# The skip product D xs: from a TensorE matmul to a VectorE operation on the product in PSUM

## The chip, the cores and the metric

One Trainium2 chip, one of its NeuronCores. A NeuronCore has five engines that run side by side and meet only at semaphores: TensorE (PE, with its weight loads as PEld), VectorE (DVE), ScalarE (ACT), GpSimd (POOL) and SyncE (SP), which issues DMAs here. The metric is the device time of one execution in microseconds; lower is better. Traces give the span from the first to the last instruction, and the granted TensorE clock as a share of its full speed.

## The reference

One block of a small model on `x` of 8 sequences x 512 tokens x 128 channels, all in fp32: a normalisation with a modulation per sequence, a selective-scan mixer, a gated residual, a second normalisation, and two routed experts beside a shared one. What the change touches is the last part of the mixer:

```python
xs = jax.nn.silu(xconv)                       # [b, t, d]
...
C = Cp @ W_C.T                                # linear in xs
# a scan over t with 16 states per channel; ssum is the sum of the states
_, ssum = jax.lax.scan(step, s0, (A_disc..., Bx...))
y = C * ssum + D_param * xs                   # D_param: one number per channel
return jnp.einsum('btd,ed->bte', y, W_out) * jax.nn.silu(z)
```

The result is multiplied by the gate `ga`, `x` is added, and the second half (normalise, modulate, choose an expert by the sign of one score, run three networks with a hidden width of 512, multiply by `gb`, add) follows.

## The kernel before

The layout is transposed: channels on the 128 partitions, a sequence's 512 tokens along the free axis. A tile of one sequence is 128x512 fp32, which fills one of the eight PSUM banks. `xs_all`, `zs_all` (silu of z) and `x_res` (x) hold all eight sequences in SBUF.

After a start in which all sequences are normalised, projected and convolved (to about 47 us), the loop over the sequences begins. Turn i of it runs the scan of sequence i; beside it, in the same turn, goes the mixing tail of sequence j = i - 1 and the last expert tiles of sequence f = i - 2. A turn has 32 places, and a table `AT` (with `MULT_AT`, `ADD_AT`) gives every step its place; each engine's queue is written out by hand in that order, and semaphores join the queues. Once the last scan is done, sequence 7's tail and the remaining expert tiles run with no scan beside them. I call a turn a stage, and stage i the one whose combine is that of sequence i - 1 (stages 1 to 7); the time behind the last scan is the tail.

One turn holds these parts:

- ACT makes the decay of one state into one of three PSUM banks (L557). DVE makes the scan of that state (L845), 16 per sequence, and the products b u for five of the eight pairs of states (L829). POOL makes the products of the other three pairs (L931), adds up the pairs of states (L951), folds the pair into `s_sum` (L958) and adds the last two states (L964, twice); `s_sum` of sequence i - 1 is complete in turn i.
- The tail of a sequence shares one PSUM bank, `misc`, and goes from engine to engine: PE makes C in `misc` (L385); DVE's `combine` waits for C and for `s_sum` and writes y = C * s_sum to SBUF (L860), behind the first two scans of the turn; PE's `out_projection` makes the projection in `misc` (L389, L390); DVE multiplies by the gate and silu(z), in place in `misc` (L864), and adds x to give `x2` (L871); PE centres it (L394), ACT squares (L616), PE averages (L402), ACT makes the reciprocal root (L620, L624), DVE normalises (L877), ACT modulates (L632), PE makes the gate's score (L407), DVE masks (L885), POOL subtracts (L971).
- PE's other work are the expert tiles, a pair of a hidden product (L422) and an output product (L434), with ACT's relu (L640) between them, and some products for later sequences (L370, L378).

Every fp32 product of 128x512 appears in the trace as two PE instructions, so "x2" is one product.

The skip term D xs is folded into the projection: W_out (C s_sum + D xs) = W_out (C s_sum) + (W_out D) xs. Early in the kernel POOL multiplies `w_out` by the column `d` once (L985, `w_skip`), and `out_projection` accumulates two products in the same bank: `w_skip` with `xs` (L389), then `w_out` with `y_sb` (L390). PE waits for y ahead of both, because until `combine` has read C, `misc` isn't free. POOL's `sum_pair` waits for y's semaphore before it writes `s_sum` again.

Of the kernel before, what the change touches and what calls it, by code (L numbers as in the profile page):

```python
# [8 lines left out]
ALU = mybir.AluOpType  # L9
ACT = mybir.ActivationFunctionType  # L10

BATCH, T, D = 8, 512, 128
# [50 lines left out]
def adaln_kernel(nc, x, xT, cols, conv_rows, wsq, wmod, wlow, w1, w2, ident, b_dram, outT):  # L63
    ctx = ExitStack()
    with ctx:
        def sb(name, shape, dt=FP32):
            return ctx.enter_context(nc.sbuf_tensor(name, shape, dt))

        def sem(name):
            return ctx.enter_context(nc.semaphore(name))  # L70
# [12 lines left out]
        mean_mat = sb("mean_mat", [128, 128])  # L83
        gate_diff = sb("gate_diff", [128, 1])
        gate_rep = sb("gate_rep", [128, 128])
        w_skip = sb("w_skip", [128, D])
        gb_inv = sb("gb_inv", [128, BATCH])
        gb_diag = sb("gb_diag", [128, BATCH, 128])
        m_dt = sb("m_dt", [128, D])
# [12 lines left out]
        def col(name, i=0, n=1):  # L102
            return cols_sb[:, COLS[name][0] + i:COLS[name][0] + i + n]

        w_xc, w_z, w_out = (wsq_sb[:, k * D:(k + 1) * D] for k in range(3))
# [5 lines left out]
        xs_all = sb("xs_all", [128, BATCH * T])  # L111
# [22 lines left out]
        s_sum = sb("s_sum", [128, T])  # L134
        y_sb = sb("y_sb", [128, T])
# [13 lines left out]
        net_out, misc = bank[:, 6, :], bank[:, 7, :]  # L149

        ld_cols, ld_wsq, ld_wmod, ld_wlow = sem("ld_cols"), sem("ld_wsq"), sem("ld_wmod"), sem("ld_wlow")
        ld_w1, ld_w2, ld_ident, ld_xT = sem("ld_w1"), sem("ld_w2"), sem("ld_ident"), sem("ld_xT")
        ld_conv, taps_set = sem("ld_conv"), sem("taps_set")
        ld_x = [sem(f"ld_x_{n}") for n in range(len(X_LOADS))]
        cen_set, skip_set, diag_set, consts_set, gate_sub, gate_set = sem("cen_set"), sem("skip_set"), sem("diag_set"), sem("consts_set"), sem("gate_sub"), sem("gate_set")
        cond_done, mod_mm, mod_step, mod_done = sem("cond_done"), sem("mod_mm"), sem("mod_step"), sem("mod_done")
        low_mm, low_done, a_exp_done, a_ready = sem("low_mm"), sem("low_done"), sem("a_exp_done"), sem("a_ready")

# [8 lines left out]
        u_done, u_copied, decay_done, scan_done = sem("u_done"), sem("u_copied"), sem("decay_done"), sem("scan_done")  # L167
        bu_dve, bu_pool, added, sum_done = sem("bu_dve"), sem("bu_pool"), sem("added"), sem("sum_done")
        sum_part = sem("sum_part")
        c_mm,  y_done, o_mm = sem("c_mm"), sem("y_done"), sem("o_mm")  # L170
        attn_done, x2_done, cen2_mm, sq2_done = sem("attn_done"), sem("x2_done"), sem("cen2_mm"), sem("sq2_done")
        var2_mm, ln2_done, rstd2_done = sem("var2_mm"), sem("ln2_done"), sem("rstd2_done")
        xn2_done, h2_done, gate_mm = sem("xn2_done"), sem("h2_done"), sem("gate_mm")
# [6 lines left out]
        def seq(tile, b):  # L180
            return tile[:, b * T:(b + 1) * T]
# [83 lines left out]
        def _(pe):  # L265
# [89 lines left out]
            pe.wait_ge(ld_w2, 16)  # L355
            pe.wait_ge(gate_set, 1)
            pe.wait_ge(cen_set, 2)
            pe.wait_ge(skip_set, 1)
            pe.wait_ge(diag_set, BATCH)
            pe.wait_ge(conv_done, 2 * (BATCH - PE_TAPS))  # L360
            pe.wait_ge(xs_done, BATCH)
# [24 lines left out]

            def out_projection(j):
                pe.wait_ge(y_done, j + 1)
                nc.tensor.matmul(misc, w_skip[:], seq(xs_all, j), start=True, stop=False)  # L389
                nc.tensor.matmul(misc, w_out, y_sb[:], start=False, stop=True).then_inc(o_mm, 1)  # L390

            def centre2(j):
                pe.wait_ge(x2_done, j + 1)
# [50 lines left out]
            def last_steps():  # L444

                j, f = LAST, LAST - 1
                expert_tile(f, EARLY_TILES)
                expert_tile(f, EARLY_TILES + 1)
                out_projection(j)
                expert_tile(f, EARLY_TILES + 2)  # L450
                centre2(j)
                expert_tile(f, EARLY_TILES + 3)
                variance2(j)
                for t in range(EARLY_TILES + 4, TILES - 1):
                    expert_tile(f, t)
                gate(j)
                expert_tile(f, TILES - 1)
                for t in range(TILES):
                    expert_tile(j, t)

            for i in range(BATCH):
                j, f = i - 1, i - 2
                mix, rest = 0 <= j, 0 <= f
                for s in range(PLACES):
                    if i == 0 and s in FIRST_B_AT.values():
                        b_projection(list(FIRST_B_AT.values()).index(s) + 1, f)
                    if i == 0 and s in FIRST_DT_AT.values():
                        dt_projection(list(FIRST_DT_AT.values()).index(s) + 1, j)
                    if mix and s == AT["o"]:
                        out_projection(j)  # L470
                    if mix and s == AT["cen"]:
                        centre2(j)
                    if mix and s == AT["var"]:
                        variance2(j)
                    if mix and s == AT["gate"]:
                        gate(j)
                    if mix and i + FIRST_STEP < BATCH and s == AT["dt"]:
                        dt_projection(i + FIRST_STEP, j)
                    if s == AT["c"]:
                        c_projection(i)  # L480
                    if rest and s in places("late_tile", LATE_TILES):
                        expert_tile(f, EARLY_TILES + places("late_tile", LATE_TILES).index(s))
                    if mix and i + FIRST_STEP < BATCH and s == AT["b"]:
                        b_projection(i + FIRST_STEP, f)
                    if mix and s in places("tile", EARLY_TILES):
                        expert_tile(j, places("tile", EARLY_TILES).index(s))
# [223 lines left out]
        def _(dve):  # L710
# [146 lines left out]
            def combine(j):  # L857
                dve.wait_ge(c_mm, j + 1)
                dve.wait_ge(sum_done, j + 1)
                nc.vector.tensor_tensor(y_sb[:], misc, s_sum[:], ALU.mult).then_inc(y_done, 1)  # L860

            def residual1(j):
                dve.wait_ge(o_mm, j + 1)
# [28 lines left out]
            for i in range(BATCH):  # L892
                j, mix = i - 1, i > 0
                for s in range(PLACES):
                    for g in DVE_GROUPS:
                        if s == MULT_AT[g]:
                            multiply(i, g)
                    if s % 2 == 0:
                        scan(i, s // 2)
                    if i == 0 and s - 5 in FIRST_DT_AT.values():  # L900
                        dt_sum(list(FIRST_DT_AT.values()).index(s - 5) + 1, misc)
                    if mix and s == AT["combine"]:
                        combine(j)
                    if mix and s == AT["x2"]:
                        residual1(j)
                    if mix and s == AT["xn2"]:
                        normalise2(j)
                    if mix and s == AT["mask"]:
                        mask_first(j)
                    if mix and i + FIRST_STEP < BATCH and s == AT["dt_sum"]:  # L910
                        dt_sum(i + FIRST_STEP, misc)
            last_sum()
            combine(LAST)
            residual1(LAST)
            normalise2(LAST)
# [4 lines left out]
        def _(pool):  # L920
            def first_rstd(n):
                first, end = X_LOADS[n]
                g = slice(CHUNKS * first, CHUNKS * end)
                pool.wait_ge(moments_done, 3 * n + 3)
                nc.gpsimd.tensor_tensor(a_rstd[:, g], a_var[:, g], half_neg[:, g], ALU.pow).then_inc(rstd_done, 1)  # L925
# [27 lines left out]
            def sum_pair(i):  # L953

                pool.wait_ge(added, ADDS * i + ADDS)
                if i > 0:
                    pool.wait_ge(y_done, i)
                nc.gpsimd.tensor_tensor(s_sum[:], s_acc[:, 0], s_acc[:, 1], ALU.add).then_inc(sum_part, 1)  # L958

            def add_state(i, k):  # L960
# [17 lines left out]
                nc.gpsimd.tensor_tensor(w_taps[:], conv_rep[:], w_xc.unsqueeze(1).to_broadcast([128, TAPS, D]),  # L978
                                        ALU.mult).then_inc(taps_set, 1)

            def skip_weights():

                pool.wait_ge(ld_wsq, 16)
                pool.wait_ge(ld_cols, 16)
                nc.gpsimd.tensor_tensor(w_skip[:], w_out, col("d").to_broadcast([128, D]), ALU.mult).then_inc(skip_set, 1)  # L985

            def gate_diagonals():
                pool.wait_ge(mod_done, 2)
                pool.wait_ge(ld_ident, 16)
                for b in range(BATCH):  # L990
                    nc.gpsimd.tensor_tensor(gb_diag[:, b], ident_sb[:], gb_inv[:, b:b + 1].to_broadcast([128, 128]),
                                            ALU.mult).then_inc(diag_set, 1)
# [7 lines left out]
            first_rstd(1)  # L1000
            first_rstd(2)
            first_rstd(3)
            skip_weights()
            first_rstd(4)
            gate_diagonals()
            first_u()
            multiply(0, 0)
            for i in range(BATCH):
                j, f = i - 1, i - 2
# [60 lines left out]
```

## Time and profile before

| | |
|---|---|
| time, three runs | 327.21, 327.47, 328.0 us; median 327.47 |
| the profiled execution | 330.59 us, with a span of 328.8 |
| busy, share of the span | PE 284.8 us (87%), DVE 251.2 (76%), POOL 226.7 (69%), ACT 217.8 (66%) |
| chain that ended last, by engine | PE 50%, DVE 16%, ACT 15%, POOL 6% |
| the skip product (L389), all sequences | 16 instructions, 9.7 us busy |
| combine (L860), all sequences | 8 instructions, 5.5 us busy |

In the page's row of 40 slices DVE is at nine tenths or more from slice 16 to slice 34, PE from slice 12 to the end, and the clock granted to PE is half of full speed between about 51 and 102 us and full elsewhere. Idle time is named with what ended it: "[1.36 <-POOL s_sum L964]" says that the engine stood for 1.36 us until that instruction of POOL was done.

### The profile page before, as it was taken

To read this page: it belongs to the slowest core of one execution; us is meant where nothing else is said; L and a number is where in the kernel's file an instruction comes from. 1 tells how busy PE (TensorE), PEld (TensorE's weight loads), DVE (VectorE), ACT (ScalarE), POOL (GpSimd) and SP (SyncE) were. 2 spreads that over 40 slices of the span, in tenths; PEclk is the share of its full clock that TensorE was granted. 3 is DMA by queue.
4 is the path that set the end of the run, shared out by engine and by line. 5 is a ranking of instruction groups with operands and counts; after the bars stand their busy time and mean duration, and the time that the engine had idled before them with its cause. 6 is when DMAs were issued, how large, how long until landed. Compare 5 with 4: busy or idle time off the path is not lost.

```text
span 328.8 us, 2690 instructions
## 1 busy us (share of the span) xinstructions
PE 284.8 (87%) x624; PEld 114.0 (35%) x624; DVE 251.2 (76%) x339; ACT 217.8 (66%) x347; POOL 226.7 (69%) x129
## 2 busy tenths in 40 slices
PE   3799755562779999999999899989989998998996
PEld 3344310100224433443343344334334433433442
DVE  4677488986778989999998998999899899632000
ACT  1047999965267858976875886687588658534433
POOL 1425704999389959998999899899989979800000
PEclk9999997555557999999999999999999999999999
DMA  7965705428216422743363274236416000000000
GB/s 212 339 275 231 285 0 162 170 78 269 109 65 220 138 93 98 247 141 121 123 231 133 88 231 163 113 103 238 154 69 220 0 1 33 0 0 2 32 0 32
DMA packets 16049, 42.87 MB, mean 130 GB/s; under 512 B 1633, under 2 KB 6113, under 8 KB 15905
## 3 DMA queue, kind: packets, MB, share of 16 engines
q1 hardware_dynamic: 15744, 42.28, 37.5%
q10 hardware_dynamic: 288, 0.42, 0.4%
q8 instruction: 5, 0.08, 0.1%
q14 instruction: 12, 0.09, 0.1%
HBM read 40.34 MB, written 2.36 MB: 130 GB/s over the span
## 4 chain that ended last, share of the span: by engine, by line
PE 50%; DVE 16%; ACT 15%; issue 9%; POOL 6%; DMA 2%; SPq 1%; DVEq 0%; ACTq 0%; POOLq 0%
PE bank L422 14%; PE bank L434 13%; DVE s_ring L845 8%; DVE bu_ring L829 4%; POOL s_acc L951 4%; ACT bank L557 3%; PE bank L378 3%; PE bank L407 3%; PE bank L402 3%; PE bank L389 3%; PE bank L394 2%; DMA wlow_sb<-in_wlow 2%; PE bank L390 2%; POOL s_sum L964 2%; ACT bank L620 1%
## 5 line engine op out<-in xcount | busy, mean ns | idle before, releaser
L845 DVE TENSOR_TENSOR_SCAN s_ring<-bank,bu_ring 128x512 f32<-128x512 f32 x128 | 148.7, 1206 | 4.9 <-ACT bank L557 4.6
L951 POOL TENSOR_TENSOR s_acc<-s_acc,s_ring 128x1024 f32<-128x1024 f32 x40 | 94.2, 2356 | 13.9 <-DVE s_ring L845 12.4
L434 PE MATMUL bank<-g_ring,w_sb 128*128 128x512 f32 x192 | 98.7, 596 | 1.5 <-ACT g_ring L640 1.5
L422 PE MATMUL bank<-h,w_sb 128*128 128x512 f32 x192 | 98.3, 599 | 0.0
L557 ACT ACTIVATE bank<-dt_all,a_neg 128x512 f32<-128x512 f32 x128 | 85.8, 685 | 17.1 <-DVE s_ring L845 17.0
L640 ACT ACTIVATE g_ring<-bank,cols_sb 128x512 f32<-128x512 f32 x96 | 65.6, 684 | 46.8 <-PE bank L422 46.7
L931 POOL TENSOR_TENSOR bu_ring<-b_rep,u_two 128x1024 f32<-128x1024 f32 x24 | 56.4, 2353 | 0.1
L422 PEld LDWEIGHTS bank<-h,w_sb 128*128 128x128 f32 x192 | 37.1, 193 | 47.0 <-issue 45.6
L434 PEld LDWEIGHTS bank<-g_ring,w_sb 128*128 128x128 f32 x192 | 35.8, 190 | 50.0 <-issue 39.9
L829 DVE TENSOR_TENSOR bu_ring<-b_rep,bank 128x1024 f32<-128x1024 f32 x40 | 47.5, 1204 | 0.0
L951 POOL TENSOR_TENSOR s_acc<-s_ring 128x1024 f32<-128x1024 f32 x8 | 18.8, 2350 | 18.2 <-DVE s_ring L845 18.2
L964 POOL TENSOR_TENSOR s_sum<-s_sum,s_ring 128x512 f32<-128x512 f32 x15 | 19.0, 1267 | 1.2
L378 PE MATMUL bank<-xs_all,m_dt 128*128 128x512 f32 x14 | 12.2, 970 | 8.2 <-DVE dt_all L795 6.0
L925 POOL TENSOR_TENSOR a_rstd<-a_var,half_neg 128x8 f32<-128x8 f32 (+1 forms) x5 | 6.9, 1388 | 17.0 <-DVE a_var L743 17.0
L407 PE MATMUL bank<-h,gate_rep 128*128 128x512 f32 x16 | 10.0, 707 | 6.7 <-ACT h L632 6.7
L370 PE MATMUL bank<-xs_all,wsq_sb 128*16 128x512 f32 x14 | 10.7, 855 | 5.2 <-ACT b_sb L524 5.2
L752 DVE TENSOR_SCALAR s_ring<-s_ring,a_mean,a_rstd 128x128 f32<-128x128 f32 x32 | 9.6, 365 | 6.7 <-POOL a_rstd L925 6.7
L389 PE MATMUL bank<-xs_all,w_skip 128*128 128x512 f32 x16 | 9.7, 694 | 3.5 <-DVE y_sb L860 3.0
L385 PE MATMUL bank<-xs_all,m_c 128*128 128x512 f32 x16 | 9.2, 661 | 4.0 <-DVE dt_all L795 4.0
L498 ACT ACTIVATE zs_all<-bank,mod 128x512 f32<-128x512 f32 x8 | 6.1, 777 | 9.5 <-DVE gb_inv L782 6.8
L971 POOL TENSOR_TENSOR h<-h 128x512 f32<-128x512 f32 x7 | 8.9, 1272 | 5.0 <-DVE h L885 5.0
L394 PE MATMUL bank<-x_two,cen 128*128 128x512 f32 x16 | 10.0, 707 | 1.6 <-DVE x_two L871 1.6
(101 smaller groups left out, 263.5 us busy)
## 6 DMA issues: line engine op xcount, KB each, us to landing
b_rep<-b_dram SPq DMA_DIRECT2D x64, 512.0 KB, 4.5
x_res<-in_xT SPq DMA_DIRECT2D x1, 2048.0 KB, 12.8
outT<-out_sb SPq DMA_DIRECT2D x8, 256.0 KB, 2.1
s_ring<-in_x SPq DMA_DIRECT2D x3, 512.0 KB, 8.3
w_sb<-in_w SPq DMA_DIRECT2D x2, 768.0 KB, 11.2
s_ring<-in_x SPq DMA_DIRECT2D x2, 256.0 KB, 3.9
wmod_sb<-in_wmod ACTq DMA_DIRECT2D x1, 384.0 KB, 3.8
b_dram<-b_sb SPq DMA_DIRECT2D x8, 32.0 KB, 1.6
```

The lines of the kernel that those rows point to most:

```text
L378: nc.tensor.matmul(misc, m_dt[:], seq(xs_all, p), start=True, stop=True).then_inc(dt_mm, 1)
L389: nc.tensor.matmul(misc, w_skip[:], seq(xs_all, j), start=True, stop=False)
L407: nc.tensor.matmul(misc, gate_rep[:], h2[:, 0], start=True, stop=True).then_inc(gate_mm, 1)
L422: nc.tensor.matmul(hidden_bank(n), w1_sb[:, e, m * 128:(m + 1) * 128], h2[:, e], start=True, stop=True).then_inc(hid_mm, 1)
L434: nc.tensor.matmul(net_out, w2_sb[:, e, m], g_ring[:, n % G_RING], start=False, stop=(t == TILES - 1)).then_inc(net_mm, 1)
L557: nc.scalar.activation(bank[:, q % A_RING, :], dt_all[:, i], ACT.Exp, scale=a_neg[:, n:n + 1]).then_inc(decay_done, 1)
L640: nc.scalar.activation(g_ring[:, n % G_RING], hidden_bank(n), ACT.Relu, bias=col("b1", t)).then_inc(hid_done, 1)
L829: nc.vector.tensor_tensor(bu_ring[:, (GROUPS * i + g) % BU_RING], b_rep[:, g], u_ps.unsqueeze(1).to_broadcast([128, PAIR, T]), ALU.mult).t ...
L845: nc.vector.tensor_tensor_scan(s_ring[:, group % S_RING, n % PAIR], bank[:, q % A_RING, :], bu_ring[:, group % BU_RING, n % PAIR], 0.0, AL ...
L931: nc.gpsimd.tensor_tensor(bu_ring[:, (GROUPS * i + g) % BU_RING], b_rep[:, g], u_two[:, i % 2].unsqueeze(1).to_broadcast([128, PAIR, T]), ...
L951: nc.gpsimd.tensor_tensor(s_acc[:], first, s_ring[:, (GROUPS * i + g) % S_RING], ALU.add).then_inc(added, 1)
L964: nc.gpsimd.tensor_tensor(s_sum[:], s_sum[:], s_ring[:, (q // PAIR) % S_RING, k], ALU.add).then_inc(sum_part if k == 0 else sum_done, 1)
```

## The change

`w_skip`, its semaphore and POOL's step that makes it go. `out_projection` is left with one product. `combine` becomes two operations of DVE: the first multiplies C by `s_sum` in place, in PSUM; the second waits for the first through a semaphore of its own (`cs_done`) and makes y = xs * d + (C s_sum), reading the product in PSUM and writing `y_sb` in SBUF. `sum_pair` waits for `cs_done` instead of `y_done`.

```diff
             def out_projection(j):
                 pe.wait_ge(y_done, j + 1)
-                nc.tensor.matmul(misc, w_skip[:], seq(xs_all, j), start=True, stop=False)
-                nc.tensor.matmul(misc, w_out, y_sb[:], start=False, stop=True).then_inc(o_mm, 1)
+                nc.tensor.matmul(misc, w_out, y_sb[:], start=True, stop=True).then_inc(o_mm, 1)
...
             def combine(j):
                 dve.wait_ge(c_mm, j + 1)
                 dve.wait_ge(sum_done, j + 1)
-                nc.vector.tensor_tensor(y_sb[:], misc, s_sum[:], ALU.mult).then_inc(y_done, 1)
+                nc.vector.tensor_tensor(misc, misc, s_sum[:], ALU.mult).then_inc(cs_done, 1)
+                dve.wait_ge(cs_done, j + 1)
+                nc.vector.scalar_tensor_tensor(y_sb[:], seq(xs_all, j), col("d"), misc,
+                                               ALU.mult, ALU.add).then_inc(y_done, 1)
...
                 pool.wait_ge(added, ADDS * i + ADDS)
                 if i > 0:
-                    pool.wait_ge(y_done, i)
+                    pool.wait_ge(cs_done, i)
                 nc.gpsimd.tensor_tensor(s_sum[:], s_acc[:, 0], s_acc[:, 1], ALU.add).then_inc(sum_part, 1)
...
-            def skip_weights():
-
-                pool.wait_ge(ld_wsq, 16)
-                pool.wait_ge(ld_cols, 16)
-                nc.gpsimd.tensor_tensor(w_skip[:], w_out, col("d").to_broadcast([128, D]), ALU.mult).then_inc(skip_set, 1)
...
             first_rstd(3)
-            skip_weights()
             first_rstd(4)
```

PE's one wait for `skip_set`, ahead of its loop, goes as well.

## Rows read from the trace of the kernel before

**Rows 1.** Busy time by stretch: engine, busy us (instructions), then clock, DMA share, GB/s.

```profile
110.00:139.00 29.00, 28.75 (x65) 11.48 (x64) 26.73 (x27) 23.01 (x39) 24.79 (x14) 1.00 0.45 147
...
197.00:226.00 29.00, 27.84 (x63) 11.36 (x62) 27.05 (x27) 21.48 (x35) 27.23 (x15) 1.00 0.43 157
```

**Rows 2.** Timeline of DVE, a steady stage: start, duration, instruction, idle before it and releaser.

```profile
203.86 0.69 DVE L860 TENSOR_TENSOR y_sb<-bank,s_sum 128x512 f32<-128x512 f32 x1 [1.36 <-POOL s_sum L964]
204.47 2.33 DVE L845 TENSOR_TENSOR_SCAN s_ring<-bank,bu_ring 128x512 f32<-128x512 f32 x2
206.72 0.73 DVE L864 SCALAR_TENSOR_TENSOR bank<-bank,mod,zs_all 128x512 f32<-128x512 f32 x1
207.48 0.69 DVE L871 TENSOR_TENSOR x_two<-bank,x_res 128x512 f32<-128x512 f32 x1
...
232.84 0.69 DVE L860 TENSOR_TENSOR y_sb<-bank,s_sum 128x512 f32<-128x512 f32 x1 [1.35 <-POOL s_sum L964]
```

**Rows 3.** Timeline of POOL, the same stage.

```profile
210.50 2.36 POOL L951 TENSOR_TENSOR s_acc<-s_acc,s_ring 128x1024 f32<-128x1024 f32 x1 [0.89 <-DVE s_ring L845]
...
217.99 1.27 POOL L971 TENSOR_TENSOR h<-h 128x512 f32<-128x512 f32 x1 [0.51 <-DVE h L885]
...
230.12 2.61 POOL L964 TENSOR_TENSOR s_sum<-s_sum,s_ring 128x512 f32<-128x512 f32 x2
```

**Rows 4.** Timeline of PE, the same stage.

```profile
204.61 1.13 PE L389 MATMUL bank<-xs_all,w_skip 128*128 128x512 f32 x2
```

**Rows 5.** Timeline of DVE, combine and L864 of stages 1 to 3.

```profile
81.74 0.66 DVE L860 TENSOR_TENSOR y_sb<-bank,s_sum 128x512 f32<-128x512 f32 x1
...
86.28 0.76 DVE L864 SCALAR_TENSOR_TENSOR bank<-bank,mod,zs_all 128x512 f32<-128x512 f32 x1 [1.63 <-PE bank L390]
...
114.50 0.66 DVE L860 TENSOR_TENSOR y_sb<-bank,s_sum 128x512 f32<-128x512 f32 x1
...
118.99 0.76 DVE L864 SCALAR_TENSOR_TENSOR bank<-bank,mod,zs_all 128x512 f32<-128x512 f32 x1 [1.58 <-PE bank L390]
...
145.26 0.69 DVE L860 TENSOR_TENSOR y_sb<-bank,s_sum 128x512 f32<-128x512 f32 x1 [0.78 <-POOL s_sum L964]
...
148.69 0.76 DVE L864 SCALAR_TENSOR_TENSOR bank<-bank,mod,zs_all 128x512 f32<-128x512 f32 x1 [0.49 <-PE bank L390]
```

**Rows 6.** Timeline of PE, stages 1 to 3.

```profile
82.46 2.08 PE L389 MATMUL bank<-xs_all,w_skip 128*128 128x512 f32 x2 [3.02 <-DVE y_sb L860]
84.33 1.92 PE L390 MATMUL bank<-y_sb,wsq_sb 128*128 128x512 f32 x2
...
95.96 2.08 PE L407 MATMUL bank<-h,gate_rep 128*128 128x512 f32 x2 [1.49 <-ACT h L632]
...
117.07 1.02 PE L389 MATMUL bank<-xs_all,w_skip 128*128 128x512 f32 x2
117.93 1.02 PE L390 MATMUL bank<-y_sb,wsq_sb 128*128 128x512 f32 x2
...
146.77 1.02 PE L389 MATMUL bank<-xs_all,w_skip 128*128 128x512 f32 x2
```

**Rows 7.** Groups of instructions by line: busy us, mean ns, idle before, releaser.

```profile
L795 DVE SCALAR_TENSOR_TENSOR dt_all<-dt_log,bank 128x512 f32<-128x512 f32 x8 | 5.4, 678 | 5.3 <-ACT dt_log L543 5.2
```

**Rows 8.** Timeline of POOL, at the start.

```profile
23.47 0.40 POOL L985 TENSOR_TENSOR w_skip<-wsq_sb,cols_sb 128x128 f32<-128x128 f32 x1
28.23 1.64 POOL L925 TENSOR_TENSOR a_rstd<-a_var,half_neg 128x8 f32<-128x8 f32 x1 [4.36 <-DVE a_var L743]
```

**Rows 9.** Timeline of PE, the tail.

```profile
289.77 1.13 PE L389 MATMUL bank<-xs_all,w_skip 128*128 128x512 f32 x2
```

**Rows 10.** Timeline of DVE, the tail.

```profile
289.02 0.69 DVE L860 TENSOR_TENSOR y_sb<-bank,s_sum 128x512 f32<-128x512 f32 x1
...
291.79 0.76 DVE L864 SCALAR_TENSOR_TENSOR bank<-bank,mod,zs_all 128x512 f32<-128x512 f32 x1 [2.08 <-PE bank L390]
```

**Rows 11.** Busy time by stretch (as in rows 1), the last stretch at half clock.

```profile
101.00:102.00 1.00, 1.00 (x2) 0.34 (x1) 1.00 (x2) 0.52 (x1) 1.00 (x1) 0.51 0.89 238
```

More of the change, by code:

```diff
@@ L85, in adaln_kernel @@
         gate_rep = sb("gate_rep", [128, 128])
-        w_skip = sb("w_skip", [128, D])
         gb_inv = sb("gb_inv", [128, BATCH])
@@ L154, in adaln_kernel @@
         ld_x = [sem(f"ld_x_{n}") for n in range(len(X_LOADS))]
-        cen_set, skip_set, diag_set, consts_set, gate_sub, gate_set = sem("cen_set"), sem("skip_set"), sem("diag_set"), sem("consts_set"), sem("gate_sub"), sem("gate_set")
+        cen_set, diag_set, consts_set, gate_sub, gate_set = sem("cen_set"), sem("diag_set"), sem("consts_set"), sem("gate_sub"), sem("gate_set")
         cond_done, mod_mm, mod_step, mod_done = sem("cond_done"), sem("mod_mm"), sem("mod_step"), sem("mod_done")
@@ L169, in adaln_kernel @@
         sum_part = sem("sum_part")
-        c_mm,  y_done, o_mm = sem("c_mm"), sem("y_done"), sem("o_mm")
+        c_mm, cs_done, y_done, o_mm = sem("c_mm"), sem("cs_done"), sem("y_done"), sem("o_mm")
         attn_done, x2_done, cen2_mm, sq2_done = sem("attn_done"), sem("x2_done"), sem("cen2_mm"), sem("sq2_done")
@@ L357, in _ @@
             pe.wait_ge(cen_set, 2)
-            pe.wait_ge(skip_set, 1)
             pe.wait_ge(diag_set, BATCH)
```

## The prediction

> **What bounds the kernel now.** I read first the busy time by stretch, then the timelines of VectorE, GpSimd and TensorE through one steady stage, then the places where the first three stages and the end differ from it.
>
> A stage is one turn of the outer loop; `combine(j)` starts each one's mixing part. From the fourth stage on two combines lie 232.84 - 203.86 = 28.98 us apart [rows 2]. In such 29.00 us PE is busy 27.84, DVE 27.05, POOL 27.23 [rows 1]: three engines are nearly full, so busy shares decide nothing. The waits do. DVE waits 1.36 us ahead of `combine` for POOL's last `s_sum` [rows 2]. POOL waits 0.89 for a scan of DVE ahead of the add at 210.50 and 0.51 for the mask `h` of DVE at 217.99; from there to the `s_sum` that ends at 232.73 its instructions follow each other without a wait [rows 3]. So DVE and POOL hold each other in one ring: combine, two scans, L864, L871, two scans, POOL's add, the rest of POOL's work, `s_sum`, combine. DVE's 1.36 is a part of that ring and no spare time. PE isn't in the ring there: it reaches L389 at 204.61, just behind y (203.86 + 0.69 = 204.55) [rows 2, 4].
>
> In stages 1 and 2 it is otherwise. DVE comes to L864 and waits 1.63 and 1.58 us for L390 [rows 5]; PE has in 110 to 139 us 28.75 of 29.00 [rows 1]. There PE is in the path. In stage 3 that wait is 0.49, and `combine` already waits 0.78 for POOL [rows 5].
>
> **The price of the two edits.** *Removed:* L389, two PE passes at fp32. From stage 2 on the pair takes 1.02 us, and L390 starts 0.86 behind it (117.07 to 117.93). In stage 1 PE runs at half clock: L389 takes 2.08, and L390 ends at 84.33 + 1.92 = 86.25 [rows 6]; if L390 starts in L389's place and takes 2.08 itself, it ends 1.71 nearer to y.
> *Added:* on DVE a second operation. What was one step of 204.47 - 203.86 = 0.61 us (the distance to the scan behind it) becomes two. The first writes to PSUM and the second waits for it through a semaphore: the trace has this very pair in L864 and L871, where the second starts 207.48 - 206.72 = 0.76 us behind the first [rows 2]; as L864's durations run up to 0.76 [rows 5] I take 0.77. The new operation's kind (two tensors, one in PSUM, a column as factor, result in SBUF) is near L795, 678 ns [rows 7], which is L860's size, so its own step to the scan behind it is 0.61 again. Sum 0.77 + 0.61 against 0.61: **+0.77 us of DVE per combine**, eight times. From both sides: as little as 0.58 (a step without a wait after an operation of 0.66), as much as 0.80 (L864 of 0.76 in the early stages [rows 5], and the gap). I stay at 0.77 since it is read off the same pair. y then comes 0.77 to 0.80 later.
> *Also removed:* `w_skip` on POOL, 0.40 us once at 23.47; behind it POOL idles 4.36 us for DVE's `a_var` [rows 8], so nothing comes of it, nor of PE's wait for it, long over at the point where it stood. POOL's first `s_sum` of a sequence now waits for the first of the two operations instead of y; that is done at 204.6 and `s_sum` is at work 25 us later: nothing. SP, the DMAs and ScalarE's instructions are unchanged.
>
> One rule of the Trainium skill speaks against the 0.77. The rows: L871, with a wait for its own engine's semaphore, starts 0.76 behind an operation of 0.73; a scan without one starts 0.61 behind an operation of 0.69 [rows 2]. The page "VectorE: DVE Perf Modes", section "The DRAIN you can't avoid", says that the semaphore between two chained operations costs nothing extra, because the next one can't start before the pipe is empty in any case. The trace doesn't agree: an operation that isn't held back starts 0.08 ahead of the end of the one before, the held one 0.03 behind it. By the page the added step would be 0.61 and the sum below about +0.3 instead of +1.44.
>
> **The sum, stage by stage.** I follow the shift of `x2` (L871) against the time before; all that comes behind it in a stage hangs on it, through PE's centring, ScalarE, DVE's queue and POOL's add, so it moves as a block.
> 1. Stage 1 (combine at 81.74): y comes 0.80 later, the remaining matmul is 1.71 nearer: L390 ends at 85.34 instead of 86.25. DVE's two scans end at 85.33, so it is a tie. **-0.9**.
> 2. Stage 2 (114.50): DVE and PE arrive 0.9 early. y is ready at 113.6 + 1.46 = 115.06, PE comes at 117.07 - 0.9 = 116.17 [rows 5, 6], so the later y costs nothing and all of 0.86 is gained: o ends at 117.19, the scans at 117.2. **-1.75**, with the wait of 1.58 used up.
> 3. Stage 3 (145.26): y at 143.5 + 1.46 = 144.97, PE at 146.77 - 1.75 = 145.02 [rows 5, 6]. o ends near 146.15, but DVE is through its scans only at 147.14 (143.51 + 0.77 + 0.61 + 2.25). L864 at 147.14 instead of 148.69: **-1.55**. The new bound is DVE.
> 4. Stages 4 to 7 (combines at 174.87, 203.86, 232.84 and 261.83, the first and the last read in the same view as [rows 2]): o would be ready before the scans are through, the removed 0.86 only lets PE wait longer for y and x2, and the ring takes the full 0.77: 4 x 0.77 = 3.08. **+1.53** at the end of the scans.
> 5. The tail (289.02): POOL and the scans are done. PE has no wait to speak of at L389 (289.77, y done 289.02 + 0.69 = 289.71), and DVE then waits 2.08 for L390 [rows 9, 10]. y comes 0.77 later, one matmul less is 0.86 off: -0.09. From there PE works through to the end. **+1.44**.
>
> The profiled execution took 330.59 us around a span of 328.8, so it would take 332.0. The median of the runs shown is 327.47; I put the same difference on it: **328.9 us**, 0.44% slower. Under 0.3% (1.0 us) I take the kernel as unchanged.
>
> **Rivals.**
> *POOL paces the steady stages and DVE has room.* The 1.36 us ahead of `combine` would then swallow the 0.77, and the gains of stages 1 and 2 would stay: -1.75 - 0.09 = -1.84, 325.6 us, faster. The place is the wait of POOL's add at 210.50: it decides from the point where that wait is zero, so that a later scan isn't felt until 0.77 has been used up. For it: 1.36 is the longest wait of a steady stage, and POOL has no gap from 217.99 on. Against it: that same add waits 0.89 for a scan which stands behind `combine` in DVE's queue [rows 3]. Chance 0.08.
> *The second operation costs only an unwaited step, 0.61.* By steps: -1.10, -1.96, -1.93, then 4 x 0.61 = 2.44 to +0.51, tail -0.25: +0.3, 327.8 us, no change. For it: the operations have the same sizes; against it the pair L864 and L871 [rows 2]. This is what the page of the Trainium skill would make of it. Chance 0.10.
> *The clock rises at another point.* PE's granted clock is at half until the end of 101 to 102 us (0.51 on the mean of that stretch) [rows 11], which is 1.2 of 2.4 GHz, and PE works without a break from 95.96 on [rows 6]. In the changed kernel that stretch starts 0.9 earlier, and I let the rise come with it. PE is in the path there, and a microsecond more at half clock costs 0.5. Should the rise stay where it is, +0.45; should it come up to 3 us later, half of the 6 us of unbroken work (a choice, nothing here shows it), +1.5: 330.4 us. Should it come that much earlier, DVE's own waits of that stage end the gain at about 1.3: 327.6 us. Chances 0.10 and 0.07.
> *The early gains don't come,* because something else holds L864 in stages 1 to 3 (a scan or ScalarE): 7 x 0.77 - 0.09 = +5.3, 332.8 us. Against it: DVE's wait there is put down to L390, twice 1.6 [rows 5]. Chance 0.05.
>
> **How the numbers follow.** The forecast itself has 0.60, with 328.3 to 329.6 as its own range (0.58 to 0.80 for the step, and the half microsecond if the clock's rise doesn't move). Some 0.07 of it lies under the bound of 328.45. Slower: 0.53 + 0.10 + 0.05 = 0.68. Same: 0.07 + 0.10 + 0.07 = 0.24. Faster: 0.08. The range 327.1 to 331.0 leaves out the first and the last rival, 0.13, and a little of the rest.
>
> **What would show it.** Between combines of stages 4 to 7 the profile should show 29.75 us instead of 28.98; DVE's busy time grows by 8 x 0.7 us, PE's falls by L389's two passes per sequence; the wait of POOL's add grows from 0.89 to 1.66 and DVE's 1.36 stays. L864 waits no longer for PE in stages 2 and 3. The prediction is wrong if the steady distance stays at 29.0 (first rival), if the new operation's step is 0.6 (second), if the first combines don't come nearer by 0.9 and 1.75 (fourth), or if the clock rises elsewhere than near 101 us (third).

## The result, and the profile after

The changed kernel takes 330.96 us (median of 13 runs, 329.28 to 332.35) against 328.07 for the kernel before (13 runs, 326.81 to 331.28): ratio 1.0082, 95% interval 1.0052 to 1.0112, some 2.7 us slower. The forecast was 1.44 us, from 327.47 to 328.9. The profiled execution took 331.07 us, with a span of 329.3.

The first lines of the page after, as on the page before: busy us by engine, then the shares in 40 slices and the granted clock.

```profile
span 329.3 us, 2664 instructions
## 1 busy us (share of the span) xinstructions
PE 276.6 (84%) x608; PEld 110.1 (33%) x608; DVE 256.7 (78%) x347; ACT 217.9 (66%) x347; POOL 226.8 (69%) x128
...
PEclk9999997555559999999999999999999999999999
```

DVE is 5.5 us busier (8 x 0.7 was expected), PE 8.2 less. PE's half-speed stretch ends at 98.34 us (the granted clock is 0.83 on the mean of 98 to 99 us) instead of 101.98; more of that below.

A steady stage on DVE after, which answers to [rows 2]; L857 and L859 are the two operations in the place of L860.

```profile
201.98 0.70 DVE L857 TENSOR_TENSOR bank<-bank,s_sum 128x512 f32<-128x512 f32 x1 [1.38 <-POOL s_sum L964]
202.72 0.75 DVE L859 SCALAR_TENSOR_TENSOR y_sb<-xs_all,cols_sb,bank 128x512 f32<-128x512 f32 x1
203.38 2.33 DVE L842 TENSOR_TENSOR_SCAN s_ring<-bank,bu_ring 128x512 f32<-128x512 f32 x2
205.63 0.73 DVE L864 SCALAR_TENSOR_TENSOR bank<-bank,mod,zs_all 128x512 f32<-128x512 f32 x1
...
231.78 0.70 DVE L857 TENSOR_TENSOR bank<-bank,s_sum 128x512 f32<-128x512 f32 x1 [1.38 <-POOL s_sum L964]
...
289.58 0.70 DVE L857 TENSOR_TENSOR bank<-bank,s_sum 128x512 f32<-128x512 f32 x1
```

The combines lie 29.80 us apart, 0.82 more than the 28.98 before, and the wait for POOL is 1.38, where it was 1.36. From combine to the scan it is 0.74 + 0.66 = 1.40 instead of 0.61. POOL in the same stage, which answers to [rows 3]:

```profile
205.79 2.35 POOL L951 TENSOR_TENSOR s_acc<-s_ring 128x1024 f32<-128x1024 f32 x1 [0.37 <-DVE s_ring L842]
209.41 2.36 POOL L951 TENSOR_TENSOR s_acc<-s_acc,s_ring 128x1024 f32<-128x1024 f32 x1 [1.27 <-DVE s_ring L842]
...
216.90 1.27 POOL L971 TENSOR_TENSOR h<-h 128x512 f32<-128x512 f32 x1 [0.51 <-DVE h L885]
```

POOL's wait for DVE's scans grew from 0.89 to 0.37 + 1.27 = 1.64, as the ring asked for (1.66), in two pieces. PE now stands idle in two places of a stage where it had no wait before (one row from each of two stages):

```profile
203.52 1.13 PE L387 MATMUL bank<-y_sb,wsq_sb 128*128 128x512 f32 x2 [0.92 <-DVE y_sb L859]
```

```profile
177.34 1.12 PE L391 MATMUL bank<-x_two,cen 128*128 128x512 f32 x2 [0.78 <-DVE x_two L871]
```

The two waits, 0.92 + 0.78 = 1.70 us, are about the 0.86 of the removed product and the 0.82 by which the stage grew. Combine and L864 in stages 1 to 3 after, which answer to [rows 5]:

```profile
81.41 0.67 DVE L857 TENSOR_TENSOR bank<-bank,s_sum 128x512 f32<-128x512 f32 x1
...
85.03 0.76 DVE L864 SCALAR_TENSOR_TENSOR bank<-bank,mod,zs_all 128x512 f32<-128x512 f32 x1
...
112.47 0.70 DVE L857 TENSOR_TENSOR bank<-bank,s_sum 128x512 f32<-128x512 f32 x1 [0.31 <-POOL s_sum L964]
...
116.12 0.73 DVE L864 SCALAR_TENSOR_TENSOR bank<-bank,mod,zs_all 128x512 f32<-128x512 f32 x1
...
142.38 0.70 DVE L857 TENSOR_TENSOR bank<-bank,s_sum 128x512 f32<-128x512 f32 x1 [0.78 <-POOL s_sum L964]
```

L864 waits for PE in none of them. The three stages take 32.76 + 30.76 + 29.61 = 93.13 us in the profile before and 90.77 after, 2.36 less. With 0.8 more in each of the four stages behind them the two profiled spans differ by 0.5 us, the medians by 2.9. So the profiled pair holds an early gain that the medians don't show. That was the question for the experiments.

### The profile page after: what moved, and what is told of

Same layout as the page of the kernel before. It is cut to its first block, busy times and chain, and to the rows that moved or that the text cites. A ratio compares the mean times of both kernels' runs of the same rounds, so it can differ in the third digit from the quotient of the medians.

```text
span 329.3 us, 2664 instructions
## 1 busy us (share of the span) xinstructions
PE 276.6 (84%) x608; PEld 110.1 (33%) x608; DVE 256.7 (78%) x347; ACT 217.9 (66%) x347; POOL 226.8 (69%) x128
## 3 DMA queue, kind: packets, MB, share of 16 engines
HBM read 40.34 MB, written 2.36 MB: 130 GB/s over the span
## 4 chain that ended last, share of the span: by engine, by line
PE 28%; DVE 27%; ACT 18%; issue 13%; POOL 9%; DMA 2%; SPq 1%; POOLq 0%; DVEq 0%; ACTq 0%
DVE s_ring L842 14%; PE bank L419 7%; DVE bu_ring L826 6%; PE bank L431 6%; POOL s_acc L951 5%; ACT bank L554 5%; POOL s_sum L964 3%; PE bank L404 3%; PE bank L391 3%; PE bank L399 3%; PE bank L376 2%; DMA wlow_sb<-in_wlow 2%; DVE bank L857 2%; ACT h L629 2%; DVE bank L864 2%
## 5 line engine op out<-in xcount | busy, mean ns | idle before, releaser
L951 POOL TENSOR_TENSOR s_acc<-s_acc,s_ring 128x1024 f32<-128x1024 f32 x40 | 94.5, 2361 | 11.4 <-DVE s_ring L842 9.9
L431 PEld LDWEIGHTS bank<-g_ring,w_sb 128*128 128x128 f32 x192 | 35.8, 190 | 50.0 <-issue 39.7
L376 PE MATMUL bank<-xs_all,m_dt 128*128 128x512 f32 x14 | 11.4, 912 | 8.3 <-DVE dt_all L792 6.0
L387 PE MATMUL bank<-y_sb,wsq_sb 128*128 128x512 f32 x16 | 9.8, 700 | 8.3 <-DVE y_sb L859 8.3
L613 ACT ACTIVATE sq<-bank 128x512 f32<-128x512 f32 x8 | 4.8, 597 | 12.5 <-PE bank L391 12.5
```

The lines of the kernel that those rows point to most:

```text
L376: nc.tensor.matmul(misc, m_dt[:], seq(xs_all, p), start=True, stop=True).then_inc(dt_mm, 1)
L431: nc.tensor.matmul(net_out, w2_sb[:, e, m], g_ring[:, n % G_RING], start=False, stop=(t == TILES - 1)).then_inc(net_mm, 1)
L951: nc.gpsimd.tensor_tensor(s_acc[:], first, s_ring[:, (GROUPS * i + g) % S_RING], ALU.add).then_inc(added, 1)
```

## The experiments

Theory A is the prediction's: the ring takes the longer step in full, PE's relief counts only early and in the tail. Theory B: PE's relief is worth nothing, the time is the added operation. Theory C was set up after the first four runs: A, but the early gain hangs on where PE's clock rises in the execution.

**1. The change once more.**

> The changed kernel once more, on the chip of the next three. Theory A (the ring of VectorE and GpSimd takes every longer step from stage 4 on; TensorE is in the path only in stages 1 and 2): 29.8 us between the combines of stages 4 to 7, L864 without a wait for TensorE in stages 2 to 7, and a time of +1.5 to +3 us against before, by where the clock rises. Theory B (TensorE's relief is worth nothing anywhere, and the time is the added operation alone, as far as it isn't hidden): the same +2.7, but then the two halves of the change, taken alone, must give +2.7 and 0.

Measured: 331.49 us, ratio 1.0082 (1.0049 to 1.0114). Stages 4 to 6 take 29.8 each, stages 1 to 3 again 90.77, with the clock's rise near 99.5 us (98.3 in the first profile after). The result repeats.

**2. The added operation alone.**

```diff
-nc.vector.tensor_tensor(y_sb[:], misc, s_sum[:], ALU.mult).then_inc(y_done, 1)
+nc.vector.tensor_tensor(misc, misc, s_sum[:], ALU.mult).then_inc(cs_done, 1)
+dve.wait_ge(zero_set, 1)
+dve.wait_ge(cs_done, j + 1)
+nc.vector.scalar_tensor_tensor(y_sb[:], seq(xs_all, j), zero_col[:], misc,
+                               ALU.mult, ALU.add).then_inc(y_done, 1)
...
-pool.wait_ge(y_done, i)
+pool.wait_ge(cs_done, i)
```

> The kernel before with its product w_skip kept on TensorE, and VectorE's second operation put in (y = xs times a column of zeros + C s_sum, so the result is unchanged). Theory A: no early gain is left to pay for it; +0.8 in stage 1, 0 in stage 2 (y is early there), about +0.3 in stage 3 (its wait of 0.49 goes first), 4 x 0.82 in stages 4 to 7, +0.8 in the tail: +5.2 us. Theory B: as the whole change, +2.7.

Measured: 332.87 us, ratio 1.0132 (1.0083 to 1.0181), +4.3 us: between the two theories, and both 5.2 and 2.7 lie inside the interval or on its edge (2.7 to 5.9). The profile decides more. A steady stage takes 201.68 to 231.54, 29.86 us, with the product still on PE:

```profile
201.68 0.70 DVE L863 TENSOR_TENSOR bank<-bank,s_sum 128x512 f32<-128x512 f32 x1 [1.37 <-POOL s_sum L971]
202.48 0.75 DVE L866 SCALAR_TENSOR_TENSOR y_sb<-xs_all,zero_col,bank 128x512 f32<-128x512 f32 x1
...
231.54 0.70 DVE L863 TENSOR_TENSOR bank<-bank,s_sum 128x512 f32<-128x512 f32 x1 [1.37 <-POOL s_sum L971]
...
289.48 0.70 DVE L863 TENSOR_TENSOR bank<-bank,s_sum 128x512 f32<-128x512 f32 x1
```

Beside the profile of run 5 below, whose clock rose about as early (94.5 us; here 93.4), stages 1 to 3 are longer by 0.88, 0.27 and 0.29, the four behind them by 3.37 together, the tail by 0.8: 5.6 us. That is theory A stage by stage, and twice what theory B asks for; 0.07 of each stage is the wait for `zero_set`, which the change doesn't have (run 10). (The spans differ by 4.5 only, because the first combine of this execution came 1.1 us earlier.)

**3. The removed product alone.** (It leaves D xs out.)

```diff
-nc.tensor.matmul(misc, w_skip[:], seq(xs_all, j), start=True, stop=False)
-nc.tensor.matmul(misc, w_out, y_sb[:], start=False, stop=True).then_inc(o_mm, 1)
+nc.tensor.matmul(misc, w_out, y_sb[:], start=True, stop=True).then_inc(o_mm, 1)
```

> The kernel before without the product L389, and nothing in its place: D xs is left out of the output. Theory A: -1.7 in stage 1, -0.86 in stage 2, -0.49 in stage 3 (the wait that is there), 0 in stages 4 to 7, -0.86 in the tail: -3.9 us, or -2.6 where the clock rises earlier and TensorE isn't late in stage 2; 28.98 us between the combines of stages 4 to 7, as before. Theory B: 0.

Measured: 324.67 us, ratio 0.9881 (0.9841 to 0.9921), -3.9 us. Theory B falls: the relief is worth something. It is worth nothing in the ring:

```profile
199.40 0.69 DVE L859 TENSOR_TENSOR y_sb<-bank,s_sum 128x512 f32<-128x512 f32 x1 [1.37 <-POOL s_sum L963]
...
228.41 0.69 DVE L859 TENSOR_TENSOR y_sb<-bank,s_sum 128x512 f32<-128x512 f32 x1 [1.38 <-POOL s_sum L963]
...
284.61 0.69 DVE L859 TENSOR_TENSOR y_sb<-bank,s_sum 128x512 f32<-128x512 f32 x1
```

A steady stage takes 29.01 us, as before. From the last combine to the end of the span it takes 323.5 - 284.61 = 38.9 us against 328.8 - 289.02 = 39.8 [rows 10]: the 0.86 of the tail. In run 2 the same stretch takes 330.1 - 289.48 = 40.6, 0.8 more; together the two cancel in the change, as step 5 had it.

**4. The new form for sequences 0 and 1 only.**

```diff
+DVE_SKIP = (0, 1)
...
+if j not in DVE_SKIP:
+    nc.tensor.matmul(misc, w_skip[:], seq(xs_all, j), start=True, stop=False)
+nc.tensor.matmul(misc, w_out, y_sb[:], start=j in DVE_SKIP, stop=True).then_inc(o_mm, 1)
...
```

`combine` has the two operations for these two sequences and the one operation for the others.

> The new form (two VectorE operations, no w_skip product) for sequences 0 and 1 alone, whose mixing is in stages 1 and 2; the old form for sequences 2 to 7. Theory A: the early gains without the later price, -0.9 in stage 1 and -0.85 in stage 2: -1.8 us, or -0.9 where the clock rises early; faster than both kernels. Theory B: +0.8 to +1.6, twice the added step.

Measured: 328.04 us, ratio 0.999 (0.9961 to 1.0019), or -1.3 to +0.6 us. The gain of 1.8 and theory B's loss of 0.8 to 1.6 lie outside; the gain of 0.9 and no change at all lie inside. The time doesn't tell these two apart. In the profile the clock is full from about 94.4 us on:

```profile
83.03 0.68 DVE L864 TENSOR_TENSOR bank<-bank,s_sum 128x512 f32<-128x512 f32 x1
...
86.66 0.76 DVE L873 SCALAR_TENSOR_TENSOR bank<-bank,mod,zs_all 128x512 f32<-128x512 f32 x1
...
113.18 0.70 DVE L864 TENSOR_TENSOR bank<-bank,s_sum 128x512 f32<-128x512 f32 x1 [0.80 <-POOL s_sum L973]
...
143.09 0.69 DVE L869 TENSOR_TENSOR y_sb<-bank,s_sum 128x512 f32<-128x512 f32 x1 [0.80 <-POOL s_sum L973]
```

Here L873 is the kernel before's L864. Stage 1 takes 30.15 us and stage 2 29.91, to be laid beside run 5.

**5. The kernel before once more.**

> The kernel before once more, for a second execution of it with its clock. Theory C: the rise comes at another point than 101.98 us; if it is earlier, the distance from the first to the second combine is shorter than 32.76 by about half of the time gained, and L864's wait in stage 2 is under 1.58. If the rise is no cause, the two distances of the first stages stay at 32.76 and 30.76 wherever it comes.

One run, 327.41 us. By stretch (columns as in [rows 1]), the clock rises between 94 and 95 us, not at the end of 101 to 102 [rows 11]; then PE's first gate product, which waits as long as in [rows 6]; then DVE in stages 1 and 2:

```profile
94.00:95.00 1.00, 0.00 (x0) 0.00 (x0) 1.00 (x2) 1.00 (x2) 1.00 (x2) 0.76 0.00 0
```

```profile
95.36 1.12 PE L407 MATMUL bank<-h,gate_rep 128*128 128x512 f32 x2 [1.48 <-ACT h L632]
```

```profile
81.15 0.67 DVE L860 TENSOR_TENSOR y_sb<-bank,s_sum 128x512 f32<-128x512 f32 x1
...
85.69 0.76 DVE L864 SCALAR_TENSOR_TENSOR bank<-bank,mod,zs_all 128x512 f32<-128x512 f32 x1 [1.63 <-PE bank L390]
...
112.19 0.69 DVE L860 TENSOR_TENSOR y_sb<-bank,s_sum 128x512 f32<-128x512 f32 x1 [0.79 <-POOL s_sum L964]
...
115.60 0.76 DVE L864 SCALAR_TENSOR_TENSOR bank<-bank,mod,zs_all 128x512 f32<-128x512 f32 x1 [0.48 <-PE bank L390]
```

The same kernel, and its stage 1 takes 31.04 us instead of 32.76, stage 2 29.72 instead of 30.76. L864's wait in stage 2 is 0.48 instead of 1.58: PE isn't late there when its clock rises early. The three stages take 90.36, less than the 90.77 of the changed kernel. Against this execution the profiled change shows no early gain but a loss of 0.4; against the one that the prediction read, a gain of 2.4. Neither pair is at equal clocks, since in the changed kernel's own profile the clock rose at 98.34 us, behind the start of the first gate product. The pair of runs 4 and 5 is nearer to that: in both the clock rose ahead of the gate product. From combine to the gate's multiplication (L864 here) stage 1 takes 86.66 - 83.03 = 3.63 us with the new form and 85.69 - 81.15 = 4.54 with the old, from there to the next combine 26.52 and 26.50. So the new form gains 0.9 in stage 1 with an early rise too. In stage 2 it takes 29.91 against 29.72, a loss of 0.2.

**6 and 7. The clock held up, first try.** Idle products on PE in the waits between 47 and 96 us, in both kernels. `WARM` adds up to 20 of them, and PE has 40 instructions more in each profile; the 22 of the expectations is a miscount, as are 25 and 26 for runs 8 and 9, which have 23 and 24.

```diff
+WARM = {"b2": 3, "b3": 2, "dt3": 1, "dt4": 3, "dt5": 2, "c0": 4, "o0": 3, "cen0": 1, "gate0": 1}
...
+def warm(name):
+    for _ in range(WARM.get(name, 0)):
+        nc.tensor.matmul(net_out, w1_sb[:, 0, 0:128], w1_sb[:, 0], start=True, stop=True)
...
```

> The kernel before with 22 idle products on TensorE (two matrices of w1 into the PSUM bank of net_out, overwritten before anyone reads it) put into the waits of TensorE's queue between 47 and 96 us, so that its clock doesn't fall. Theory A with the clock as the thing that was mis-sized (theory C): the clock stays at full, stage 1 ends as early as in an execution with the earliest rise, and TensorE isn't late in stage 2: faster than before by 1 to 5 us, stages 4 to 7 unchanged at 28.98. Theory B: no change, or slower by what the idle products delay.

> The changed kernel with the same 22 idle products. Theory C: with a full clock L864 never waits for TensorE after the first stages, so the removed product is worth nothing ahead of the tail and the added 0.8 counts in every stage: +5.0 to +5.7 us against warm_before (6 to 7 x 0.8, no gain in the tail), where the pair without them differs by +2.7. If the early gain doesn't come from the clock, the difference stays at +2.7.

Measured: 324.63 us for the kernel before (ratio 0.9877, 0.9836 to 0.9919), 327.5 for the changed one (0.9972, 0.9941 to 1.0002). Both are 3 to 4 us faster than the same kernel without idle work. Their difference is 2.9, not the 5.0 to 5.7 that theory C asked for: a miss. The profile of the first shows why the test was no clean one: the clock fell where the expert tiles begin, after PE had waited 2.08 us for the first gate product,

```profile
90.00:92.00 2.00, 1.24 (x2) 0.59 (x3) 2.00 (x2) 2.00 (x4) 2.00 (x2) 0.83 0.01 2
92.00:94.00 2.00, 2.00 (x4) 0.80 (x3) 1.75 (x3) 0.37 (x1) 1.84 (x2) 0.50 0.00 0
```

and L864's wait in stage 2 was 1.55 again. In run 7 the clock fell elsewhere (0.66 on the mean of 80 to 85 us) and was full from 85 us on, so the two kernels weren't held alike.

**8 and 9. The clock held up, second try,** with 4 (in the changed kernel 5) idle products ahead of the first out projection and 3 ahead of the gate.

> As warm_before, with 25 idle products (4 ahead of the first out projection, 3 ahead of the first gate product), since in warm_before the clock still fell from 91 to 94 us, just as the expert tiles began. Theory C: the clock is full to the end, L864's wait in stage 2 falls from 1.55 to about 0.5, stages 1 to 3 take about 87.5 us instead of 89.0, and the time is 1 to 1.5 us under warm_before, 5 us under before.

> The changed kernel with 26 idle products (5 and 3 at these two places). Theory C: full clock to the end; against warm2_before +4 to +4.5 us (about +0.8 in stage 1, +0.2 each in stages 2 and 3, where 0.5 of wait is there to pay, 4 x 0.8 behind them), more than the +2.7 and +2.9 of the two pairs whose clock falls. If the early gain is no matter of the clock, the difference stays near +2.8.

Measured: 322.95 us (ratio 0.9841, 0.9789 to 0.9892; six runs from 322.10 to 323.74) and 327.33 (0.9961, 0.9929 to 0.9992; twelve runs from 326.44 to 328.70). The difference of the medians is 4.4 us, as expected. The two intervals against before are too wide to part it from 2.9 by themselves. The two lists, taken side by side, part it: their means differ by 4.5 us, and from their scatter I estimate 0.7 to either side. With the clock full through stages 1 to 3 (1.00 in each stretch), stage 2 of the two:

```profile
107.12 0.69 DVE L872 TENSOR_TENSOR y_sb<-bank,s_sum 128x512 f32<-128x512 f32 x1 [0.93 <-POOL s_sum L976]
107.73 2.33 DVE L857 TENSOR_TENSOR_SCAN s_ring<-bank,bu_ring 128x512 f32<-128x512 f32 x2
110.40 0.76 DVE L876 SCALAR_TENSOR_TENSOR bank<-bank,mod,zs_all 128x512 f32<-128x512 f32 x1 [0.34 <-PE bank L396]
```

```profile
108.69 0.70 DVE L869 TENSOR_TENSOR bank<-bank,s_sum 128x512 f32<-128x512 f32 x1 [0.92 <-POOL s_sum L976]
109.43 0.75 DVE L871 SCALAR_TENSOR_TENSOR y_sb<-xs_all,cols_sb,bank 128x512 f32<-128x512 f32 x1
110.09 2.33 DVE L854 TENSOR_TENSOR_SCAN s_ring<-bank,bu_ring 128x512 f32<-128x512 f32 x2
112.34 0.73 DVE L876 SCALAR_TENSOR_TENSOR bank<-bank,mod,zs_all 128x512 f32<-128x512 f32 x1
```

Stages 1 to 3 take 28.41 + 29.55 + 29.62 = 87.58 and 29.19 + 29.91 + 29.80 = 88.90 us: with a full clock the change has no early gain, it loses 1.3 there and 3.2 behind. (The profiled spans, 320.3 and 325.5 us, differ by 5.2, because 0.8 more lies ahead of stage 1: the first combine is at 78.71 in run 8 and at 79.50 in run 9, which has one idle product more.) Run 8 is also the best version found: the old form with idle products, 1.6% faster than the kernel before.

**10. The size of the new operation.** Run 2 with the constant 0.0 in the place of the column.

> As dve_alone, but the second operation multiplies xs by the constant 0.0 instead of a column of zeros. If the column as factor is what makes the new operation 0.75 us long where 0.68 was read off a row with a constant, it takes 0.66 to 0.69 here, and the stages from the fourth on are about 0.07 shorter than in dve_alone (29.87, which also waits for two semaphores). If it is the place of the tensors that counts, it stays at 0.75.

```profile
202.87 0.70 DVE L860 TENSOR_TENSOR bank<-bank,s_sum 128x512 f32<-128x512 f32 x1 [1.36 <-POOL s_sum L967]
203.60 0.69 DVE L862 SCALAR_TENSOR_TENSOR y_sb<-xs_all,bank 128x512 f32<-128x512 f32 x1
...
232.59 0.70 DVE L860 TENSOR_TENSOR bank<-bank,s_sum 128x512 f32<-128x512 f32 x1 [1.37 <-POOL s_sum L967]
```

The new operation takes 0.69 us instead of 0.75, a stage 29.72 instead of 29.86. The column as factor costs 0.06 us. The other 0.07 of the stage is the wait for `zero_set`, which run 10 doesn't have: the second operation starts 0.73 behind the first (202.87 to 203.60), in run 2 0.80 behind it (201.68 to 202.48).

## Why the prediction was right, and what it mis-sized

The direction and the ring were right, the size only in part. The measured difference of 2.7 us is almost twice the forecast of 1.44. The measured 330.96 us lies inside the stated range of 327.1 to 331.0 by 0.04, and outside the 328.3 to 329.6 that the forecast gave itself; that it lies inside at all is partly luck, also because the median of the kernel before rose from 327.47 in the runs shown to 328.07 in all thirteen.

- *The ring* held: the added step came through in full in stages 4 to 7 (0.81 to 0.82 in three and 0.80 in the last, 3.25 us; predicted 3.08), the wait of 1.36 stayed, POOL's wait grew by 0.75 (predicted 0.77), and the rival in which POOL paces and DVE has room is out. Run 3 shows the other side of it: without the product a steady stage is no shorter.
- *The step*: 0.74 + 0.66 = 1.40, 0.79 more than 0.61. The forecast had 0.77 + 0.61, and its two errors nearly cancel. L795, from which 0.61 was read, has a constant factor; run 10 shows the difference. L864, which multiplies by a column, was in [rows 2] with 0.73. The held operation started 0.04 behind the end of the one before (201.98 + 0.70 to 202.72); the next scan, not held, starts 0.09 before L859's end. The rival of the unwaited step is out. The prediction read only a part of the Trainium skill's "VectorE: DVE Perf Modes", section "The DRAIN you can't avoid": the same section says that a next operation that is not held starts earlier. The trace agrees with that sentence, and not with a step of 0.61 as the prediction worked it out from the page.
- *The tail*: 39.7 us from the last combine (289.58) to the end, 39.8 before; predicted -0.09.
- *The early gain* is the term that was off: steps 1 to 3 have -1.55 for the first three stages. Behind them the change costs 3.25 - 0.06 = 3.2, so the 2.7 of the ratio leave about -0.5 for the stages ahead, an estimate with the interval of the ratio, 1 us to either side. Steps 1 and 3 held. From combine to L864 stage 1 takes 3.62 us instead of 4.54, -0.92 for the -0.9 of step 1, and it is 3.63 in runs 1 and 4; stage 3 takes 29.80 instead of 29.61, the +0.2 of step 3. Step 2 failed: its -0.85 rests on PE being late in stage 2, and that was so in the one execution that it read, in which the clock rose at 101.98 us. Run 5 shows an execution of the same kernel where it rose by 95 and the wait of 1.58 was 0.48; there stage 2 takes 29.72 us, 0.2 less than with the new form (29.91 in run 4 and in the profile after). With that, the three stages make -0.9 + 0.2 + 0.2 = -0.5. Runs 8 and 9 show that with a full clock the -0.9 of stage 1 goes as well (28.41 and 29.19 us).
- The profiled pair hides this. Its 2.36 are 0.92 by step 1, 0.78 in the rest of stage 1, where the clock of the changed kernel rose 3.6 us earlier, 0.85 in stage 2, as step 2 has it for this execution, and a loss of 0.19 in stage 3. Counted from the first combine, the next two came nearer by 1.70 and 2.55, not by 0.9 and 1.75: by the prediction's own signs that is its third rival, on the side of the gain. That rival was listed with prices of -1.3 to +1.5 us for the changed kernel only; the clock of the kernel *before* decided as much about what there was to gain.
- Why the rise comes at one point or another stays open, and so does a part of the spread of the kernel before: of its 61 runs beside the experiments, the 18 with a mean granted clock of 0.937 or more took 326.5 to 328.6 us, the 43 under 0.933 took 326.9 to 331.9. In these runs a low mean clock goes with every time above 328.7 us, but also with short ones.

## What to carry to other kernels

Where two engines wait for each other in a ring, as VectorE and GpSimd do here, an operation put on one of them can cost its whole step in every turn, whatever idle time the busy shares show (0.8 us here), and taking work off a third engine can give nothing (29.01 us against 28.98); look at who waits for whom in both directions before moving work. A gain read from a stretch in which TensorE's granted clock was at half should be priced for two executions, one with an early rise and one with a late: the stretch that shows the most to gain may be the unlucky one. Take the price of a new operation from a row with the same kind of scalar operand.

## What was not expected of the hardware

The same kernel's clock rose at 101.98 us in one execution and by 95 in another, with the same PE instructions in the same order ahead of it: PE's wait of 1.5 us for the first gate product was there in both, and in the second the clock rose while PE stood in that wait (no PE instruction from 94 to 95 us). The 23 idle products of run 8, whose results nobody uses, made the kernel before 5.3 us faster in the median (328.3 to 322.95), about twice what the change cost it.
